# Moving the normalisation scalings of a two-layer cross-attention kernel from VectorE to ScalarE, and a reciprocal root to GpSimd

## The diff under test

The multiplication by the rms factor (`rms_norm`), both layer norms (`ln_norm`), the group norm's affine (`group_affine`) and the widening of the group norm's factor (`widen`) are now instructions of ScalarE, placed in its order as below. VectorE computes `shift` = -mean x rstd for the layer norms' bias. The group norm's reciprocal root, before ten VectorE instructions (an integer start value and three Newton steps), is one `pow` on GpSimd over 128 x 64 elements. ScalarE's loop takes two groups a turn, since it now needs the parity of x1.

```diff
 # ScalarE
+            def rms_norm(g):
+                act.wait_ge(rms_done, g + 1)
+                for t in range(TT):
+                    last = fn(nrm[:, t, :], res[:, t, :], ACT.Identity, scale=rms[:, t:t + 1])
+                last.then_inc(nrm_done, 1)
...
+            def ln_norm(i, x, dst, g):
+                act.wait_ge(shift_done[i], g + 1)
+                for t in range(TT):
+                    last = fn(dst[:, t, :], x[:, t, :], ACT.Identity, scale=rstd[:, i, t:t + 1],
+                              bias=shift[:, i, t:t + 1])
+                last.then_inc(xh_done[i], 1)
...
+            def group_affine(g):
+                taken(act, "rstd", g)
+                for h in range(H):
+                    last = fn(z[:, h, :], z[:, h, :], ACT.Identity, scale=gn_half[:, 0, h:h + 1],
+                              bias=gn_half[:, 1, h:h + 1])
+                last.then_inc(z2_done, 1)
...
+            def widen(g):
+                act.wait_ge(grstd_done, g + 1)
+                fn(g_wide.rearrange("p t (n s) -> p (t n) s", s=S),
+                   g_rstd[:, :].unsqueeze(2).broadcast_to([P, TT * NH1, S]), ACT.Copy).then_inc(gwide_done, 1)
...
-            def both(g0, g1, g2):
+            def both(g0, g1, g2, par):
                 a, b, c = (g is not None for g in (g0, g1, g2))
                 if a: q_out(g0); k_out(0, g0); k_out(1, g0)
+                if c: group_affine(g2)
                 if b: maa_tanh(g1)
                 for n in range(NS + 3):
                     if a and n < NS: exps(n, g0)
...
+                    if c and n == 3: ln_norm(1, x2, xh2, g2)
                     if c and n == 7: xr_high(g2); relu_square(g2)
...
                     squares(g0)
-                if a: norm_T(g0)
+                    rms_norm(g0)
+                    norm_T(g0)
                 if b: gate_tanh(g1)
...
                 if b: keep("y", y_rows[:, :, :], g1)
-                if b: y_square(g1)
-                if a: exp_table()
+                if b: y_square(g1); widen(g1)
+                if a:
+                    exp_table()
+                    ln_norm(0, x1[:, par, :, :], xh, g0)
...
 # GpSimd
+            def group_power(g):
+                taken(pool, "var", g)
+                tt(g_rstd[:, :], gv[:, :], g_power[:, :], ALU.pow).then_inc(grstd_done, 1)
...
                     for t in range(3, S): read_state(t, g1)
+                    group_power(g1)
                 if a: ln_power(0, g0)
...
 # VectorE
-            def rms_norm(g):
-                dve.wait_ge(rms_done, g + 1)
-                taken(dve, "out", g)
-                for t in range(TT):
-                    last = ts(nrm[:, t, :], res[:, t, :], rms[:, t:t + 1], None, mult)
-                last.then_inc(nrm_done, 1)
...
-            def ln_norm(i, x, dst, g):
+            def ln_shift(i, g):
                 dve.wait_ge(rstd_done[i], g + 1)
-                for t in range(TT):
-                    last = ts(dst[:, t, :], x[:, t, :], mv[:, i, t, 0:1], rstd[:, i, t:t + 1], sub, mult)
-                last.then_inc(xh_done[i], 1)
+                stt(shift[:, i, :], mv[:, i, :, 0], -1.0, rstd[:, i, :], mult, mult).then_inc(shift_done[i], 1)
...
-            def widen(g):
-                taken(dve, "var", g)
-                ts(g_rstd[:, :].bitcast(i32), gv[:, :].bitcast(i32), -0.5, float(0x5f3759df), mult,
-                   add).then_inc(newton_done, 1)
-                for n in range(3):
...
             def gated(g):
-                taken(dve, "rstd", g)
-                for h in range(H):
-                    last = ts(z[:, h, :], z[:, h, :], gn_half[:, 0, h:h + 1], gn_half[:, 1, h:h + 1], mult, add)
-                last.then_inc(z2_done, 1)
                 dve.wait_ge(z2_done, g + 1)
...
                     if c and n == 2: stats_2(x2, g2); ln_var(1, g2)
-                    if c and n == 3: ln_norm(1, x2, xh2, g2)
+                    if c and n == 3: ln_shift(1, g2)
...
-                if a:
-                    rms_norm(g0)
-                    if first(g0): w1_low()
+                if a and first(g0): w1_low()
                 if c: value_gated(g2)
...
-                if b: var_out(g1); widen(g1)
-                if a: mlp_out(1, x1[:, par, :, :], g0); ln_var(0, g0); ln_norm(0, x1[:, par, :, :], xh, g0)
+                if b: var_out(g1)
+                if a: mlp_out(1, x1[:, par, :, :], g0); ln_var(0, g0); ln_shift(0, g0)
```

More of the change, by code:

```diff
@@ L49 @@
 MIX_ORDER = (2, 1, 3, 0, 4)
-SETUP = 7
+SETUP = 8
 L1_CONST = 4
@@ L136, in build @@
         mv = sb("mv", [P, 2, TT, 2])
-        vare, rstd = sb("vare", [P, 2, TT]), sb("rstd_ln", [P, 2, TT])
+        vare, rstd, shift = (sb(n, [P, 2, TT]) for n in ("vare", "rstd_ln", "shift_ln"))
         xh, xh2 = sb("xh", [P, TT, C]), sb("xh2", [P, TT, C])
@@ L163, in build @@
         sq = ruk
-        gv, g_rstd, g_t = (sb(n, [P, TT * NH1]) for n in ("gv", "g_rstd", "g_t"))
+        gv, g_rstd, g_power = (sb(n, [P, TT * NH1]) for n in ("gv", "g_rstd", "g_power"))
         z = sb("z", [P, H, T])
@@ L221, in build @@
         ss_done, ssm_done, rms_done, nrm_done = sem("ss_done"), sem("ssm_done"), sem("rms_done"), sem("nrm_done")
-        stat_done, mv_done, vare_done, rstd_done, xh_done, edge_done, sx_done = (
-            [sem(f"{n}{i + 1}_done") for i in range(2)] for n in ("stat", "mv", "vare", "rstd", "xh", "edge", "sx"))
+        stat_done, mv_done, vare_done, rstd_done, shift_done, xh_done, edge_done, sx_done = (
+            [sem(f"{n}{i + 1}_done") for i in range(2)] for n in ("stat", "mv", "vare", "rstd", "shift", "xh", "edge", "sx"))
         xx_done = sem("xx_done")
@@ L228, in build @@
         s0_done, state_done, rs_done = sem("s0_done"), sem("state_done"), sem("rs_done")
-        sq_done, newton_done, gwide_done = sem("sq_done"), sem("newton_done"), sem("gwide_done")
+        sq_done, grstd_done, gwide_done = sem("sq_done"), sem("grstd_done"), sem("gwide_done")
         z2_done, z_done = sem("z2_done"), sem("z_done")
@@ L844, in _ @@
             act.wait_ge(setup, SETUP)
[L845 to L852, removed]
+            both(0, None, None, 0)
+            both(1, 0, None, 1)
+            with act.Fori(2, GROUPS - 2, 2) as i:
+                both(i, i - 1, i - 2, 0)
+                both(i + 1, i, i - 1, 1)
+            both(GROUPS - 2, GROUPS - 3, GROUPS - 4, 0)
+            both(GROUPS - 1, GROUPS - 2, GROUPS - 3, 1)
+            both(None, GROUPS - 1, GROUPS - 2, 0)
+            both(None, None, GROUPS - 1, 1)
         @blk.gpsimd
@@ L1242, in _ @@
             nc.vector.memset(power[:, :], -0.5).then_inc(setup, 1)
+            nc.vector.memset(g_power[:, :], -0.5).then_inc(setup, 1)
             dve.wait_ge(small_w, 16 * len(SMALL))
```

## The program it belongs to

```python
# layer 0: attention of the 64 tokens of x over 64 context tokens and themselves
q  = latents @ q_w + q_b;  kv = concat([ctx, x]) @ kv_w + kv_b      # 16 heads of 16
attn_out = softmax(mask(q @ k.T / 16)) @ v @ out_w + out_b + residual
out = attn_out * rsqrt(mean(attn_out ** 2) + 1e-6) * postnorm_w
x   = gelu(out @ mlp_w1 + mlp_b1) @ mlp_w2 + mlp_b2 + residual
# layer 1: a recurrent layer, 32 heads of 8, state 8 x 8 a head
xa = ln(x, ln1_w, ln1_b);  sx = shift(xa) - xa
xw, xk, xv, xr, xg = (xa + sx * (maa + mix) for each)               # mix: small tanh product
w  = exp(-exp(time_decay + tanh(xw @ decay_w1) @ decay_w2))
r, k, v, g = xr @ Wr.T, xk @ Wk.T, xv @ Wv.T, silu(xg @ Wg.T)
for each token: out = r @ (faaaa * k v' + s);  s = k v' + w * s
y  = groupnorm(out, heads) * gn_w + gn_b
x  = x + y * g @ Wo.T
xc = ln(x, ln2_w, ln2_b);  sxc = shift(xc) - xc
x  = x + sigmoid((xc + sxc * fmaa_r) @ fWr.T) * (square(relu((xc + sxc * fmaa_k) @ fWk.T)) @ fWv.T)
```

## The kernel as it stood

| | |
|---|---|
| time, median of 3 runs | 769.95 us (768.84 to 770.61) |
| profiled execution | 764.45 us, span 762.6 us |
| busy: TensorE / its weight loads | 632.7 us (83%) / 488.7 us (64%) |
| busy: VectorE / ScalarE / GpSimd | 489.8 us (64%) / 288.3 us (38%) / 294.3 us (39%) |
| mean granted TensorE clock | 0.888 of full speed |
| the chain that ended last | TensorE 62%, VectorE 27%, issue 8%, ScalarE 1%, GpSimd 1% |
| one round in the middle: xa's transposes start on TensorE | 406.29 us, then 491.80 us |

### One profiled run, no edit

The page is one execution under the profiler, slowest core; times in us unless marked ns, Lnnn a source line. Parts: engine busy times, 40 slices in busy tenths (PEclk is TensorE's granted clock), DMA queues, the critical chain, the costliest instruction groups (busy, mean ns, idle before and its releaser), DMA issues.

```text
span 762.6 us, 11886 instructions
## 1 busy us (share of the span) xinstructions
PE 632.7 (83%) x4304; PEld 488.7 (64%) x4304; DVE 489.8 (64%) x949; ACT 288.3 (38%) x896; POOL 294.3 (39%) x244
## 2 busy tenths in 40 slices
PE   4969886998799987988799987998799987778345
PEld 4749665866587766866587766866587766555134
DVE  3342658477856679477956678566956778556642
ACT  3553462446242552346243452345243443113001
POOL 1330274136721655136621665037621555023600
PEclk9678998999989998999989998999989998869755
DMA  9410001000020000200010000100010000000000
GB/s 298 168 42 1 8 1 42 1 2 1 1 63 0 0 0 0 63 0 0 0 62 0 0 0 0 63 0 3 1 35 1 0 2 14 1 1 0 14 1 14
DMA packets 11577, 17.23 MB, mean 23 GB/s; under 512 B 1712, under 2 KB 7952, under 8 KB 11408
## 3 DMA queue, kind: packets, MB, share of 16 engines
q1 hardware_dynamic: 10960, 16.30, 6.6%
q10 hardware_dynamic: 576, 0.42, 0.2%
HBM read 14.61 MB, written 2.10 MB: 22 GB/s over the span
## 4 chain that ended last, share of the span: by engine, by line
PE 62%; DVE 27%; issue 8%; ACT 1%; POOL 1%; DMA 1%; DVEq 0%; ACTq 0%; POOLq 0%
PE bank L321 10%; PE bank L404 7%; PE bank L466 7%; PE bank L455 6%; PE bank L340 4%; DVE kv L1113 4%; PE bank L416 4%; DVE kv L1109 3%; DVE prob L1006 2%; PE bank L331 2%; PE bank L376 2%; PE bank L495 2%; PE bank L349 2%; PE bank L548 2%; DVE ruk L1094 2%
## 5 line engine op out<-in xcount | busy, mean ns | idle before, releaser
L696 ACT ACTIVATE prob<-bank,nmax 128x128 f32<-128x128 f32 x256 | 90.4, 365 | 104.9 <-DVE nmax L975 104.9
L916 POOL TENSOR_TENSOR kv<-r,kv 128x512 f32<-128x512 f32 x64 | 98.9, 1559 | 54.0 <-DVE kv L1113 54.0
L1113 DVE TENSOR_TENSOR_SCAN kv<-w_sh,kv 128x512 f32<-128x512 f32 x64 | 99.2, 1550 | 2.2
L901 POOL TENSOR_TENSOR kv<-kv,xa 128x512 f32<-128x512 f32 x32 | 39.0, 1218 | 146.5 <-DVE kv L1078 146.5
L876 POOL TENSOR_TENSOR prob<-prob,rden 128x512 f32<-128x512 f32 x64 | 68.8, 1075 | 50.8 <-DVE rden L980 50.8
L404 PE MATMUL bank<-k_T,q_T 32*128 32x128 f32 x512 | 78.0, 295 | 0.9 <-ACT prob L696 0.8
L404 PEld LDWEIGHTS bank<-k_T,q_T 32*128 32x128 f32 x512 | 65.4, 197 | 18.3 <-issue 15.0
L975 DVE TENSOR_REDUCE nmax<-bank 128x4 f32<-128x512 f32 x64 | 44.0, 688 | 45.5 <-PE bank L406 44.9
L466 PE MATMUL bank<-w,prob_T 128*128 128x256 f32 x256 | 60.2, 384 | 0.0
L889 POOL TENSOR_TENSOR rstd_ln<-vare,power 128x2 f32<-128x2 f32 x16 | 11.2, 698 | 123.5 <-DVE vare L1042 123.4
L466 PEld LDWEIGHTS bank<-w,prob_T 128*128 128x128 f32 x256 | 47.5, 190 | 14.7 <-issue 9.2
(11 more groups left out here) (189 smaller groups left out, 1414.2 us busy)
## 6 DMA issues: line engine op xcount, KB each, us to landing
h_T<-in_h_T SPq DMA_DIRECT2D x8, 512.0 KB, 4.9
x_tok<-in_x SPq DMA_DIRECT2D x8, 256.0 KB, 4.2
out<-o SPq DMA_DIRECT2D x8, 256.0 KB, 2.2
mask_i<-in_mask SPq DMA_DIRECT2D x8, 128.0 KB, 4.2
w<-in_w SPq DMA_DIRECT2D x1, 1024.0 KB, 9.9
kv<-in_rep SPq DMA_DIRECT2D x1, 512.0 KB, 7.5
rows<-in_rows ACTq DMA_DIRECT2D x1, 384.0 KB, 4.8
kv<-in_q_w SPq DMA_DIRECT2D x1, 256.0 KB, 2.9
```

Source lines behind the costliest of these rows:

```text
L696: last = fn(prob[:, n % 4, j, :], psum(f"s{n}")[:, j * P:(j + 1) * P], ACT.Exp, bias=nmax[:, n, j:j + 1], accum_out=den[:, n, j:j + 1])
L916: tt(states, r1[:, :, :, :].rearrange("p h b l -> p (h b) l"), states, mult).then_inc(rs_done, 1)
L1113: nc.vector.tensor_tensor_scan(states, w_sh[:, :, :, :].rearrange("p h b l -> p (h b l)"), states, 0.0, mult, add).then_inc(state_done, 1)
```

## Measured

New time over old: 1.0214, so slower.

The changed kernel takes 787.25 us (median of 4 runs, 785.94 to 787.72) against 770.28 us beside it: ratio 1.0214, 95% interval 1.0184 to 1.0244. It is slower by about 2%, outside the range that was given.

A forecast was written before the change was run, and what follows sets the result against it. TensorE was taken to set a round's length, idle only where another engine's result is late. From 770 us, 28 came off for the moves and 7 were added for the power: 749 us, range 728 to 785, faster 0.69.

The forecast's parts named there:

- The waits: TensorE's waits before the normalised rows' transposes (3.0 us a round) and the second layer's output product (1.3 us) would shrink.
- The size of the gain, 28 us: Moving scalings off VectorE was to save 28 us or so over seven rounds, through shorter TensorE waits and faster matmuls.
- 14 us of waiting for the rms scaling: On ScalarE the rms scaling would end near 463.6 instead of 466.1, saving about 2 us a round.
- 8 for the affine: The group norm's affine leaves VectorE's queue ahead of the gate product, saving about 1.2 us a round.
- 7 for the matmuls behind the shorter waits: TensorE's matmuls after a shortened wait would run nearer their usual length, an estimated 1 us a round.
- The layer norms are mostly hidden: VectorE's two layer norms, like the Newton steps, were said to be mostly hidden; no gain was counted for them.
- The power takes 4 to 5 us and costs 7 us in all: GpSimd's 64-element power was taken at 4 to 5 us, costing with the queue about 1 us a round.
- The hidden part: Up to some 3.5 us of GpSimd's power, ahead of the queries' eviction, was said to cost no time.
- The way to the other side: GpSimd's power priced by element takes 11 us; xa's transposes, queries and keys come 7.5 us late, about 795 us; slower 0.25.

## Looking back

### Why the prediction was wrong

The main cause of the slowdown is the power on GpSimd. It takes 10.55 us for 128 x 64 elements, it stands between the group norm's variance and the next round's xa, q and k, and it costs about 65 us: with the root and its widening put back on VectorE and every other part of the change kept, the kernel took 720.64 us (ratio 0.9398 to the kernel before) against 787.25 (ratio 1.0214) with the power; the medians differ by 66.6 us, and the ratios by 63. The rest of the change makes the kernel some 46 us faster.

- **The waits.** It was forecast that TensorE's wait before the normalised rows and its wait before the output product would shrink. Right: 24.5 us became 6.6 in the changed kernel and 11.6 became 4.2, over the whole span.
- **The size of the gain, 28 us.** Too small: measured 46. Counted were about 14 us of waiting for the rms scaling, 8 for the affine, and 7 for the matmuls behind the shorter waits (29 in all, called 28). Moved alone the rms scaling gained about 25 (745.02 us, ratio 0.9675 to the kernel before); the affine added to it gained 23 more (721.76 us). The waits were sized about right: with every move made and the root left on VectorE, the two fell by 25.6 us in the trace (24.5 to 6.3 and 11.6 to 4.2). The term that was too small is the matmuls: TensorE's busy time fell by 17.5 us, from 632.7 to 615.2, for the same matmuls. Part of it is the granted clock. In the 11.8 us behind the longer wait it was 0.74 to 0.76 of full speed in the six middle rounds, and without that wait 1.00 in three of them and 0.86 to 0.91 in the others; in the 10.6 us behind the output product's start it went from 0.84 or 0.85 in four of six rounds to 1.00 in all. The page "TensorE: Matmul & The Clock Gate" of the Trainium skill (Part 1, What's actually happening) says that the clock has two levels, 1.2 and 2.4 GHz, set by how busy the engine has been recently. By that rule, the trace agrees: a mean of 0.76 is a stretch that is partly at the lower level, behind 3 us of idling, and 1.00 is the upper level throughout. The FFN's key product, which had not been counted, also gained once the affine was moved (its wait fell from 17.7 to 13.0 us); that VectorE's shorter list in front of it is the reason is likely but not shown.
- **The layer norms are mostly hidden.** Right: 721.76 us without their move and 720.64 with it.
- **The power takes 4 to 5 us and costs 7 us in all.** This is the step that failed: the length was taken without a row that priced an element. The power takes 10.55 us. With it cut to 2 of its 64 elements, every instruction and its order kept, the kernel took 723.71 us; with 32 elements the power took 5.43 us and the kernel 740.13. So the price is 0.16 us an element. The hidden part was forecast about right, 3.5 us: TensorE's wait before the normalised xa was 1.3 us a middle round with 5.43 us of power and 6.4 with 10.55, so some 4.1 us are hidden. What goes beyond is paid in each of seven rounds and once more, whole, at the end, where nothing else is left to run: the wait before the transposes of the widened factors is 1.8 us with 2 elements, 6.5 with 32 and 11.6 with 64. A second part of the bill is the matmuls behind the wait. From 2 elements to 64 the profiled span grew by 63.3 us: 50.4 more of TensorE's idle time, and 12.9 more of its busy time for the same matmuls. In the 12 us behind the wait before the normalised xa the granted clock was 0.80 to 0.88 in the six middle rounds, and 1.00 in each of them with 2 elements.
- **How a round comes to wait.** The chain of waits of the changed kernel, one round (start us, us, what):

```profile
488.20 0.24 DVE gv L1150
...
488.50 10.56 POOL g_rstd L924
...
499.09 0.63 ACT xc L796
...
499.74 0.25 ACT L831
...
500.06 0.97 issue
501.03 0.20 ACT table L831
501.23 0.99 ACT xh L729 x2
...
502.27 1.11 PE bank L349 x4
```

The layer norm needs nothing of the power's result. It waits twice through the order of the lists: its own two-element power stands behind the long one on GpSimd, and its scaling behind the widening and a table load of 1.28 us on ScalarE, as do the evictions of q and k. With the power and its widening alone, and the layer norm left on VectorE, the kernel took 817.64 us, 50 more than before: the evictions of q and k then held the chain. That the same power costs about 65 us beside the moves and 50 without them fits with the layer norm, too, standing behind the widening on ScalarE once it is moved (TensorE waits 6.4 us before the normalised xa in a middle round then, and 4.7 with the layer norm on VectorE); this was not tried by itself.

- **The way to the other side** that was named, a price that grows with the elements at about 11 us in all, is what happened; 795 us was foreseen for it and 787 came. That the two are so close is partly luck: the gain (28 us for 46) and the loss (52 for about 65) were both taken too small, and the errors offset each other. It was held to be the less likely case, and that could have been known. In the trace of before, GpSimd also copies 64 elements:

```profile
L895 POOL COPY kv<-s 128x64 f32<-128x64 f32 x4 | 1.6, 390 | 0.0
```

This takes 0.39 us (four other copies take 0.49). So the fixed part of an instruction there is no more than that if the power is like the copy, and two elements of power cost 0.70 - 0.39 = 0.31 us or more. At 0.155 us each, 64 elements take at least 10.3 us, an estimate. That this bound lies within 3% of the measured 10.55 is chance: the three lengths of power put the fixed part at 0.38 us, just under the copy.

### What to carry to other kernels

An operation timed at a tiny size says little until its fixed part is taken off: find another instruction of the same engine that bounds the fixed part, and price the rest by the element before the size is raised. When an instruction goes to a lightly used engine, ask what stands behind it in that engine's list, here a layer norm's root and the evictions of the next round, though neither used its result. And price a move by the wait that it ends and by the matmuls behind that wait, not by the busy time that it takes off an engine; here the matmuls gave 17.5 us beside the waits' 25.6.

### What the hardware showed

A power on GpSimd costs 0.158 to 0.160 us an element of a partition (0.70 us for 2, 5.43 for 32, 10.55 for 64), while its multiplication of 512 elements takes 1.07 us, 0.002 us an element: some 75 times as dear. The page "GPSIMD Engine Reference" of the Trainium skill (section 3.1) gives about 2.6 cycles an element for an ordinary operation of two inputs; at the 1.2 GHz that the section reckons with, that is 2.2 ns, an estimate, and the trace agrees for the multiplication (1,072 ns over 512 elements, 2.1 ns each). The page has no figure for a power. Ten short instructions of VectorE with the widening copy, 3.0 us in all, did the same work, and the kernel with them was no slower than with a power of two elements: 720.64 us against 723.71.
